# A graph attention layer on one core: narrowing with the second weight stationary, its result turned back by PE

## The diff under test

- `narrow` computes a transposed result: W2's 128x128 blocks are the stationary operand and the 512 columns of the gelu's parts stream past them, 48 matmuls of 512 columns a chunk in place of 96 of 256. DVE adds the turned rows (`join`), PE turns the sum back in eight transposes (`turn_out`) within the next chunk's widening, or after the last narrowing, and `finish` adds x. `narrow` is no longer split around an `attend`.
- The second norm's scale and bias are applied by ACT to the turned rows (`y_affine`, two destinations). GpSimd's `finish_y`, the scaling of W1 and the `hidden_bias` that PE projected from W1 are gone; the order of `attend` is 0, 2, 1, 3, with 2 ahead of the first `turn_y` and 3 after the first `narrow`.
- `project_rest` runs during the source projections, from earlier loads; the load of W1 at the start is gone.
- ACT rounds W1 two units of the exponential later (220 of 256) and W2 at the same one (238), the rest of W2 is made by GpSimd after the first turned rows, and gelu's table is loaded by an ACTIVATE into `warm`. The result is stored in halves.

The diff, without declarations, semaphores and the branch for large values:

```diff
+        ATTENDED = {0: (1, slot4[1]), 2: (2, slot4[0]), 1: (3, acc4), 3: (4, slot4[2])}
...
             sp.dma_start(wq[:], Wq.rearrange("(c p) n -> p c n", p=P)).then_inc(wq_in, 16)
+            sp.dma_start(wo[:], Wo.rearrange("(c p) n -> p c n", p=P)).then_inc(wo_in, 16)
+            for dst, src in ((rest_row[:], ln1_bias), (bo_row, bo), (gamma1_row[:], ln1_scale)):
+                sp.dma_start(dst, row_vector(src)).then_inc(rows_in, 16)
             turn_mask(0, 0)
             for c in range(1, NCH):
                 sp.dma_start(htn[:, rows_of(c), :], ht_rows[:, rows_of(c), :]).then_inc(ht_in[c], 16)
             turn_mask(0, 1)
-            sp.dma_start(w1_first, W1.rearrange("(c p) n -> p c n", p=P)).then_inc(w1_first_in, 16)
-            sp.dma_start(wo[:], Wo.rearrange("(c p) n -> p c n", p=P)).then_inc(wo_in, 16)
-            for dst, src in ((gamma1_row[:], ln1_scale), (rest_row[:], ln1_bias), (bo_row, bo),
-                             (gamma2_row[:], ln2_scale), (beta2_row[:], ln2_bias)):
-                sp.dma_start(dst, row_vector(src)).then_inc(rows_in, 16)
             turn_mask(0, 2)
             turn_mask(0, 3)
...
             for c in range(NCH):
+                for half in range(2):
+                    ts = slice(half * TILES // 2, (half + 1) * TILES // 2)
+                    sp.wait_ge(summed, TILES * c + (half + 1) * TILES // 2)
+                    sp.dma_start(out_rows[:, rows_of(c), :][:, ts, :], result[:, ts, :]).then_inc(stored, 16)
                 if c < LAST:
-                    sp.wait_ge(xy_made, c + 1)
                     sp.dma_start(xr[:], x_rows[:, rows_of(c + 1), :]).then_inc(x_again, 16)
-                sp.wait_ge(summed, TILES * (c + 1))
-                sp.dma_start(out_rows[:, rows_of(c), :], result[:]).then_inc(stored, 16)
...
-                    if c:
+                    if c and c < LAST:
                         divide(c - 1, g)
                     if c < LAST:
                         make_residual(c, g)
                     elif g == 0:
+                        divide(c - 1, 0)
+                        divide(c - 1, 1)
                         pool.wait_ge(w1_hi_made, 1)
                         nc.gpsimd.tensor_tensor(w1_lo[:], w1_raw, w1_hi[:].bitcast(F32), ALU.subtract
                                                 ).then_inc(w1_lo_made, 1)
-                    else:
-                        pool.wait_ge(w2_hi_made, 1)
-                        nc.gpsimd.tensor_tensor(w2_lo[:], w2_raw, w2_hi[:].bitcast(F32), ALU.subtract
-                                                ).then_inc(w2_lo_made, 1)
-
-            def finish_y(c):
-                y = htn[:, rows_of(c), :]
-                pool.wait_ge(norm_y, LN2 * (c + 1))
-                pool.wait_ge(y_turned, c + 1)
-                nc.gpsimd.tensor_tensor(y, y, gamma2_row[:, None, :].to_broadcast(wide), ALU.mult
-                                        ).then_inc(y_scaled, 1)
-                pool.wait_ge(y_scaled, 3 * c + 1)
-                nc.gpsimd.tensor_tensor(y, y, beta2_row[:, None, :].to_broadcast(wide), ALU.add
-                                        ).then_inc(y_scaled, 1)
-                pool.wait_ge(y_scaled, 3 * c + 2)
-                nc.gpsimd.tensor_tensor(y, y, nodes[:, rows_of(c)][:, :, None].to_broadcast(wide), ALU.mult
-                                        ).then_inc(y_scaled, 1)
-                if c:
-                    pool.wait_ge(summed, TILES * c)
-                pool.wait_ge(x_again, 16 * (c + 1))
-                pool.wait_ge(y_scaled, 3 * c + 3)
-                nc.gpsimd.tensor_tensor(xy[:], xr[:], y, ALU.add).then_inc(xy_made, 1)
-
+
+
+            pool.wait_ge(y_lo_out, DC)
+            pool.wait_ge(w2_hi_made, 1)
+            nc.gpsimd.tensor_tensor(w2_lo[:], w2_raw, w2_hi[:].bitcast(F32), ALU.subtract).then_inc(w2_lo_made, 1)
             make_residual(LAST, 0)
             make_residual(LAST, 1)
-            for c in range(NCH):
-                finish_y(c)
...
             act.wait_ge(columns_made, 1)
+            act.wait_ge(made, 3)
+            for d in range(DC):
+                nc.scalar.activation(bv_wide[:, d, :], ident[:], ACT.Identity, bias=bv_col[:, d:d + 1], scale=0.0
+                                     ).then_inc(bv_spread, 1)
             keys_hi(0, [0])
             rectify(2)
...
-            def weights(step):
+            def split_weights(step):
                 if step == 0:
                     act.wait_ge(w1_in, 16)
                     act.wait_ge(scored, GT * LAST)
                     act.wait_ge(q_kept, 16 * 4)
-                    for d in range(DC):
-                        nc.scalar.activation(w1_raw[:, d, :], w1_raw[:, d, :], ACT.Copy, scale=gamma2_col[:, d:d + 1]
-                                             ).then_inc(w1_scaled, 1)
-                elif step == 1:
-                    act.wait_ge(w1_scaled, DC)
                     nc.scalar.copy(w1_hi[:], w1_raw).then_inc(w1_hi_made, 1)
-                elif step == 2:
+                else:
                     act.wait_ge(w2_in, 16)
                     nc.scalar.copy(w2_hi[:], w2_raw).then_inc(w2_hi_made, 1)
 
             SIDE = {20: 0, 26: 1, 46: 2, 52: 3}
             for u in range(PAIRS * NT):
                 exponentials(u)
-                if u == 1:
-                    act.wait_ge(rest_projected, 1)
-                    nc.scalar.copy(hidden_bias[:], acc[:, 0, 0:FC]).then_inc(hidden_made, 1)
                 if u % UG == 0 and u:
                     evacuate_context(u // UG - 1)
                 if u % UG == 2 and u > 2:
                     evacuate_sums(u // UG - 1)
                 if u % UC in SIDE and u // UC < LAST:
                     make_mask(u // UC + 1, SIDE[u % UC])
-                elif u % UC in SIDE:
-                    weights(SIDE[u % UC])
+                elif u in (PAIRS * NT - 36, PAIRS * NT - 18):
+                    split_weights(int(u == PAIRS * NT - 18))
             evacuate_context(NCH * GROUPS - 1)
             evacuate_sums(NCH * GROUPS - 1)
 
-            def y_hi(c):
+            def y_affine(c):
                 act.wait_ge(y_turned, c + 1)
                 if c == 0:
                     act.wait_ge(w1_lo_made, 1)
                     act.wait_ge(kept, 16 * 3)
-                nc.scalar.copy(yT_hi[:], slot[2][:]).then_inc(y_hi_out, 1)
+                if c >= 2:
+                    act.wait_ge(joined, DC * (c - 1))
+                for d in range(DC):
+                    for dst in (yT_hi, yT[c % 2]):
+                        nc.scalar.activation(dst[:, d, :], slot[2][:, d, :], ACT.Identity, bias=beta2_col[:, d:d + 1],
+                                             scale=gamma2_col[:, d:d + 1]).then_inc(y_out, 1)
 
             def gelu(c):
+                if c:
+                    act.wait_ge(narrowed, DC * c)
                 for f in range(FC):
                     n = c * FC + f
                     act.wait_ge(widened, n + 1)
                     if n >= 2:
                         act.wait_ge(gelu_lo, n - 1)
-                    if c:
-                        act.wait_ge(narrowed, c)
                     h = slot[f % 2][:, f // 2 % 2, :]
-                    nc.scalar.activation(g_full[:, f % 2, :], h, ACT.Gelu_apprx_tanh, bias=hidden_bias[:, f:f + 1]
-                                         ).then_inc(gelu_full, 1)
-                    nc.scalar.activation(g_hi[:, f, :], h, ACT.Gelu_apprx_tanh, bias=hidden_bias[:, f:f + 1]
-                                         ).then_inc(gelu_hi, 1)
-
-            y_hi(0)
-            act.wait_ge(hidden_made, 1)
+                    nc.scalar.activation(g_full[:, f % 2, :], h, ACT.Gelu_apprx_tanh).then_inc(gelu_full, 1)
+                    nc.scalar.activation(g_hi[:, f, :], h, ACT.Gelu_apprx_tanh).then_inc(gelu_hi, 1)
+
+
+            nc.scalar.activation(warm[:], columns[:, 0:1], ACT.Gelu_apprx_tanh).then_inc(warmed, 1)
+            y_affine(0)
             for c in range(NCH):
                 gelu(c)
                 if c < LAST:
-                    y_hi(c + 1)
+                    y_affine(c + 1)
...
+            def add_rest():
+                dve.wait_ge(rows_in, 16 * 3)
+                nc.vector.tensor_tensor(rest_row[:], rest_row[:], bo_row, ALU.add).then_inc(rest_made, 1)
+                dve.wait_ge(rest_made, 1)
+                dve.wait_ge(rest_projected, 1)
+                nc.vector.tensor_tensor(rest_row[:], rest_row[:], acc[:, 1, 0:D], ALU.add).then_inc(rest_made, 1)
...
             def add_residual(c):
-                dve.wait_ge(attended, c + 1)
+                n, src = ATTENDED[c]
+                dve.wait_ge(attended, n)
                 dve.wait_ge(residual, 2 * c + 2)
                 y = htn[:, rows_of(c), :]
-                src = slot4[1] if c == 0 else acc4 if c == 1 else slot4[2]
                 nc.vector.tensor_tensor(y, src, y, ALU.add).then_inc(mixed, 1)
-                dve.wait_ge(mixed, c + 1)
...
             def turned_y_lo(c):
```

(191 more changed lines are left out.)

23 lines of the change are left out of this document (4 added, 19 removed).

## The computation

```python
h = relu(_layernorm(x))
hs = layer_norm(h, ln1_scale, ln1_bias)               # masked by nodemask
ht = layer_norm(h_target, ln1_scale, ln1_bias)        # masked by nodemask
q = (ht @ Wq + bq).reshape(T, H, HD) / sqrt(HD)
k = (hs @ Wk + bk).reshape(S, H, HD)
v = (hs @ Wv + bv).reshape(S, H, HD)
logits = where(edge_mask[None] != 0, einsum('thd,shd->hts', q, k), NEG)
ctx = einsum('hts,shd->thd', softmax(logits), v).reshape(T, D)
ht = ht + where(tmask, ctx @ Wo + bo, 0)
ht = where(tmask, layer_norm(ht, ln2_scale, ln2_bias), 0)
ff = gelu(ht @ W1) @ W2                               # W1 256x1024, W2 1024x256
out = x + ht + ff
```

## The kernel as it stood

| | before |
|---|---|
| median of 3 runs | 559.4 us |
| the profiled execution's own time | 561.45 us |
| span of the profiled execution | 559.2 us |
| PE busy | 488.0 us (87%) |
| DVE busy | 432.0 us (77%) |
| ACT busy | 388.4 us (69%) |
| POOL busy | 349.0 us (62%) |

### One profiled run, no edit

How to read it: one execution, slowest core, us unless ns; L and a number is a source line. 1 busy time by engine, 2 the same in 40 slices (tenths; PEclk the granted TensorE clock), 3 DMA queues, 4 the chain that set the end, 5 groups by cost and what they waited for, 6 DMA issues and landing times.

```text
span 559.2 us, 9958 instructions
## 1 busy us (share of the span) xinstructions
PE 488.0 (87%) x4038; PEld 242.5 (43%) x4038; DVE 432.0 (77%) x621; ACT 388.4 (69%) x449; POOL 349.0 (62%) x169
## 2 busy tenths in 40 slices
PE   0679798999999999999999999969999769999995
PEld 0446463233322332323323333223235558888984
DVE  4878557998988998998998998958998696565351
ACT  4556765898998898988898988778882450606170
POOL 2000005997997998998998897959998650141510
PEclk9999997999999999999999999989999797999998
DMA  9999647433543763533724000700000020202011
GB/s 264 262 211 94 64 170 206 175 72 57 177 72 41 138 166 70 171 64 40 102 52 64 15 2 4 162 29 2 1 2 9 32 70 8 76 2 76 1 38 40
DMA packets 51549, 46.10 MB, mean 82 GB/s; under 512 B 35311, under 2 KB 46221, under 8 KB 50989
## 3 DMA queue, kind: packets, MB, share of 16 engines
q1 hardware_dynamic: 48992, 36.51, 27.3%
q0 software_dynamic: 2480, 8.92, 10.1%
q10 hardware_dynamic: 28, 0.01, 0.0%
HBM read 31.14 MB, written 14.81 MB: 82 GB/s over the span
## 4 chain that ended last, share of the span: by engine, by line
PE 55%; DVE 22%; ACT 13%; issue 4%; DMA 4%; ACTq 0%; SPq 0%; DVEq 0%
PE slot L1291 15%; DVE probs L984 13%; PE acc L1307 9%; PE acc L1324 7%; ACT probs L705 5%; PE slot L1201 3%; ACT maskT L654 3%; DVE g_lo L1040 3%; DMA maskT<-in_L_gnn_W 2%; PE slot L1354 2%; PE acc L1407 2%; PE acc L1409 2%; PE acc L1408 2%; PE slot L1391 2%; PE slot L1393 2%
## 5 line engine op out<-in xcount | busy, mean ns | idle before, releaser
L984 DVE SCALAR_TENSOR_TENSOR probs<-maskT,slot 128x1024 f32<-128x1024 bf16 x256 | 298.1, 1218 | 38.9 <-PE slot L1291 38.9
L705 ACT ACTIVATE probs<-probs 128x1024 f32<-128x1024 f32 x256 | 262.1, 1054 | 33.4 <-DVE probs L984 24.6
L511 POOL TENSOR_TENSOR added_up<-added_up,probs 128x1024 f32<-128x1024 f32 x96 | 227.9, 2395 | 21.3 <-ACT probs L705 21.0
L1307 PE MATMUL acc<-probs,V 128*32 128x512 f32 x1024 | 138.1, 612 | 6.0 <-ACT probs L705 4.7
L1324 PE MATMUL acc<-probs,ones 128*32 128x512 f32 x512 | 67.3, 598 | 0.0
L1291 PE MATMUL slot<-q_hi,k_hi 32*128 32x512 f32 x384 | 49.2, 502 | 15.6 <-DVE probs L984 15.1
L766 ACT ACTIVATE g_full<-slot,hidden_bias 128x512 f32<-128x512 f32 x32 | 22.2, 695 | 57.3 <-PE slot L1393 51.7
L1291 PEld LDWEIGHTS slot<-q_hi,k_hi 32*128 32x128 f32 x384 | 18.7, 184 | 99.8 <-DVE probs L984 98.4
L508 POOL TENSOR_TENSOR added_up<-probs 128x1024 f32<-128x1024 f32 x16 | 37.9, 2388 | 37.1 <-ACT probs L705 37.1
L1040 DVE TENSOR_TENSOR g_lo<-g_full,g_hi 128x512 fp32r<-128x512 f32 x32 | 36.5, 1153 | 16.9 <-ACT g_hi L768 16.9
L480 POOL DMA_DIRECT2D adj_raw<-in_adj x16 | 9.1, 567 | 60.8 <-DMA maskT<-adj_raw 50.9
(11 more groups left out here) (136 smaller groups left out, 660.0 us busy)
## 6 DMA issues: line engine op xcount, KB each, us to landing
adj_raw<-in_adj POOLq DMA_DIRECT2D x16, 512.0 KB, 5.5
maskT<-in_L_gnn_W SPq DMA_DIRECT2D x3, 1024.0 KB, 13.6
xs<-in_x SPq DMA_DIRECT2D x4, 512.0 KB, 6.8
htn<-in_L_gnn_h_target SPq DMA_DIRECT2D x4, 512.0 KB, 5.8
ht_saved<-htn SPq DMA_DIRECT2D x1, 2048.0 KB, 6.7
k_hi_saved<-k_hi SPq DMA_DIRECT2D x1, 2048.0 KB, 7.4
k_lo_saved<-k_lo SPq DMA_DIRECT2D x1, 2048.0 KB, 13.0
v_saved<-V SPq DMA_DIRECT2D x1, 2048.0 KB, 8.4
```

The costliest lines, as they stand in the source:

```text
L511: nc.gpsimd.tensor_tensor(added_up[:, pair], added_up[:, pair], at(i), ALU.add).then_inc(added, 1)
L705: nc.scalar.activation(p, p, ACT.Exp).then_inc(exped, 1)
L984: nc.vector.scalar_tensor_tensor(out=probs[:, u % RING], in0=m, scalar=MASKED if c else CEILING, in1=slot[u % SLOTS][:], op0=ALU.add, op1= ...
L1307: mm = pe.matmul(acc[HD * j:HD * j + HD, 0, :], V[:, i, h * HD:(h + 1) * HD], probs[:, (PAIRS * k + j // 2) % RING, j % 2, :], start=(i == 0),
```

## A guess before measuring

The prediction took PE to set the pace in the last stage. From 559.4 us it subtracted a net 13 us there and 5 us at the start of attention, giving about 541 us, range 534 to 550.

## Measured

The edit saved 3.6% of the run time.

| | before | after |
|---|---|---|
| median | 559.15 us (558.16 to 562.42) | 538.21 us (536.88 to 539.5) |
| the profiled execution's own time | 561.45 us | 536.88 us |
| its span | 559.2 us | 535.1 us |
| PE busy | 488.0 us (87%) | 476.6 us (89%) |
| DVE busy | 432.0 us | 425.0 us |

The ratio of after to before is 0.9636, with a 95% interval of 0.9596 to 0.9677: 3.6% faster, 20.9 us by the medians.

A forecast was written before the change was run, and what follows sets the result against it.

The forecast's parts named there:

- A steady chunk stays at 24 us, the new narrowing gives little.: Last stage: 48 matmuls at 0.23 us are 11 us, about what 96 shorter ones take; turn_out adds 1 us.
- The stall of 6 us a chunk behind join and turn_out: Strongest opposing case: narrowing, join, turn_out and finish stall PE, earlier loads delay projections; 566 us; slower by over 1%: 0.03.
- The attend of chunk 2: Last stage, around the first chunk: its 6.13 us move into a gap in which PE waits for DVE's norm.
- Two small operations of DVE's first norm: First chunk: they take 2.2 us each while GpSimd adds the residual; that addition moves behind the norm.
- the gelu's rests on DVE fall from a mean of 1.07 us to near 0.7: Last stage: with finish_y gone, g_lo should come from a mean of 1.07 us near 0.7; no separate gain given.
- Collisions with the rest of W2 and the last residual: Last stage: these two were still expected to collide with the first few g_lo operations; no size given.
- Second widening 12 us sooner: Last stage: the second widening starts at an estimated 465 us in place of 477.17, a gain of 12.
- the next chunk 4 us shorter: After the second widening: chunk 3's attend is already done, so this chunk takes 24 us, not 28.4.
- The end pays 3 us for joins and turns.: Kernel's end: two joins and eight transposes before the last sums are stored cost 3 us.
- The small matmuls ahead of attention are 5 us.: Start of attention: hidden_bias's 32 matmuls (4.32 us) go, four others (1.92 us) move to a stage with gaps; 5 us counted.
- a net of 13 us in the last stage: Last stage: gains of 12 and 4 us less 3 us at the end, a net gain of 13 us.

## Review

### Why the prediction was right, and where it missed

The prediction was 541 us, 534 to 550, and faster; 538.21 us were measured. The main cause of the gain is that GpSimd's four operations a chunk on the second norm's rows are gone. In the kernel before, with these left out alone, the time fell by 10.7 us, half of the 20.9, and the stretch from the last mask to the end by 10.2; put back into the kernel after, they cost 9.5 us. They held up DVE beside them (rests of the gelu of 2.4 to 2.8 us in place of 0.69). DVE's rests held up PE, which was busy for 4.84 of 10 us. After the pause PE ran at a granted clock of 0.50 for 5 us, where it had 1.00 once this work was left out.

- *A steady chunk stays at 24 us, the new narrowing gives little.* Right in kind: 24.2 us became 23.55. With the narrowing alone turned back to 96 short matmuls a chunk the time rose by 1.5 us, and by 2.5 us from the last mask to the end; turning the result back costs 0.87 us a chunk. The stall of 6 us a chunk behind join and turn_out, named as the way to 566 us, did not come.
- *The attend of chunk 2 (the projection of its context by Wo, 6.13 us on PE) moves into a gap in which PE waits for DVE's norm.* This term was mis-sized. With that attend put back behind the first narrowing the time rose by 1.5 us, and by 2.6 us from the last mask to the end. At the full clock it takes 3.65 us, the gap holds only part of it (1.1 us of it delays the first turn), and the 2.5 us above it were not its own: the same attend took 3.72 us in the old order once GpSimd's work was left out.
- *Two small operations of DVE's first norm, 2.2 us each beside GpSimd's residual, become short.* Right: 0.17 us each. The first widening then starts 16.0 us behind the last mask in place of 18.0.
- *With GpSimd's work on the second norm's rows (finish_y) gone, the gelu's rests on DVE fall from a mean of 1.07 us to near 0.7.* Right (0.739 over the whole span, from 1.153), but it was given no sum of its own and stood behind the attend. It was the larger part: left out of the kernel before, it took 10.2 us off the stretch from the last mask to the end, from which the whole change took 14.0. Collisions with the rest of W2 and the last residual, which the prediction named, are in the trace, 2.20, 2.29 and 2.25 us for three operations of DVE; only one of them is a rest of the gelu, the others are steps of the norm.
- *Second widening 12 us sooner, the next chunk 4 us shorter.* The 12 were mis-sized: from the last mask the second widening came 8.4 us sooner (2.0 and 6.4). The next chunk was 4.9 us shorter.
- *The end pays 3 us for joins and turns.* Mis-sized: it paid next to nothing: the stretch from the fourth widening to the end went from 29.4 to 29.35 us. Joins and transposes are there (1.31 and 0.67 us in the chain), but in the trace the first of the two stores that replace one is issued at 531.04 us, while the rows are still being summed until 531.80, and the narrowing ahead is 0.65 us shorter. Whether these two make up for all of it was not tried.
- *The small matmuls ahead of attention are 5 us.* Right: from DVE's first mask to the first score of the last chunk it is 5.4 us less (253.1 and 247.7), with 36 such matmuls put back it is 253.1 us again, and the time rose by 6.1 us.
- *What was left out.* The prediction had no term for ACT's work on W1. Before, ACT came to the scaling of W1 before the load had landed, stood 3.50 us and worked 2.19 us, with the exponentials behind it; that is the 5.4 us that the last chunk of attention lost. With ACT's work put back as before the time rose by 5.5 us and the last chunk by 4.1, ACT waiting 2.23 us there; with only the earlier place for the rounding it was 3.9 and 2.7 us. The page of before showed the wait, in its chain as 2% for the load of W1 (13.63 us).

So a net of 13 us in the last stage (12 and 4 less 3) met 14.0 measured (8.4, 4.9, 0.65 and 0.05) with its largest term and the end each off by some 3 us, in opposite ways; that the sum came so close is luck. Inside the 12, the attend was taken too large and GpSimd's work too small. The term that moved the time below the forecast is that of W1. The put-backs do not add up exactly to the change (9.5, 6.1, 5.5, 1.5 and 1.5 are 24.1 us against 20.9), and the four times behind each median spread over 1.5 to 4.2 us.

### What to carry to other kernels

An operation on GpSimd that reads SBUF is not free because GpSimd is idle: look for what DVE does beside it, and for the small operations of a norm above all, as each can take nearly as long as the whole GpSimd operation (2.2 us in place of 0.16 here). A work item that waits for a load belongs in an engine's order where the load has surely landed; eight exponentials later was enough here (W1 landed 8.8 us ahead of its rounding). A long row in a chain (6.13 us) may be long for what came before it (an idle PE, then a granted clock of 0.50), and moving it does not save its length.

### What the runs showed of the hardware

In these traces a DVE operation beside GpSimd is held or free by its operands. In the kernel before, the rest of the turned rows (the difference between them and their rounded copy) reads PSUM and SBUF and took 1.21 to 1.23 us each of four times, one of them beside a GpSimd operation (436.28 to 438.62 us). After, the same rest reads two tiles of SBUF, and with GpSimd's work put back two of half the size took 5.18 us in place of 1.4 (2 x 0.69). The Trainium skill, page "SBUF — State Buffer", section "Who interferes with whom", says that a DVE instruction with two SBUF inputs contends with a GpSimd instruction that reads SBUF and that the later one waits for the whole of the other, while one with at most one SBUF input is free outside the two-port modes; the trace agrees. The same section lists tensor_scalar among those that can take the shared pair; here one on 128x4 took 2.36 us beside GpSimd and 0.17 us alone, which agrees too.

The start varies by some 4 us from one profiled execution to the next, whatever was changed behind it: DVE's first mask began at 79.0 to 83.9 us in the ten traces. It began at 83.9 with the weights on ACT as before and at 83.6 in the old kernel without GpSimd's work on the second norm, and in both PE's last query projections took longer (14 matmuls from 75.24 to 82.49 us in the former, where after is done with them at 78.58). PE's granted clock from 70 to 76 us was 0.85 and 0.81 there, with PE busy for 3.19 and 3.49 of these 6 us; in after it was 1.00 with 5.39 us busy. What made the difference is open. The span of a single profile does not tell a gain of 4 us at the start from that; a stretch counted from the first mask does.
